# Two halves of the rows as two streams between two attentions

## What was changed

Between the attentions each half goes down its own chain. In VectorE's list the weight's quantisation stands between the maxima of the first four units. Half 1 then gets residual, layer norm and quantisation first, and half 0 follows, interleaved with the second residual and layer norm of half 1. The end of half 0 (normed query, its transpose, projection, high and low part, columns) stands inside the first four units of the second attention. After unit 3 TensorE makes the query columns of half 0, weighs half of the values of half 1, and makes the query scores of unit 4. The split of w2 moves to ScalarE's list inside and behind the second attention, and banks are dealt anew.

```diff
-WARM = {... 'columns': 2, ... 'main_q': 4, 'last': 8}
+WARM = {... 'columns': 4, ... 'main_q': 3, 'first': 4, 'last': 8}
...
 TensorE, between the attentions
+            row_scores(0, 4)
             weigh(0, 1, 0)
             weigh(0, 1, 1).then_inc(s["weighed_ps"], 1)
+            subtract(0, 4)
             turn_weighed(0, 1)
             bias_of_output(0)
+            row_scores(0, 5)
             turn_on(0, 1)
+            subtract(0, 5, (0,))
             project_on(0, 1)
+            subtract(0, 5, (1,))
...
 TensorE, second attention
-            scores(1, 0)
-            pe.wait_ge(s["qa_sb"], 5)
-            for n in range(1, 6):
-                scores(1, n)
+            row_scores(1, 0)
+            keep_warm("first", bank(5))
+            subtract(1, 0)
+            pe.wait_ge(s["qa_sb"], 3)
+            scores(1, 1)
+            turn_query(0)
+            row_scores(1, 2)
+            project_query(0)
+            subtract(1, 2)
+            scores(1, 3)                      # row_scores(1, 3) issues no query scores of unit 4
+            pe.wait_ge(s["lo_q"], 3)
+            query_rows(0)
+            query_spread(spread_hi["q"], hi["q"], 0, "hi_q", False)
+            query_spread(spread_lo["q"], lo["q"], 0, "lo_q", True)
             pe.wait_ge(s["exp_sb"], 20)
             weigh(1, 1, 0).then_inc(s["weighed_first_ps"], 1)
-            scores(1, 6)
-            scores(1, 7)
+            pe.wait_ge(s["qa_sb"], 4)
+            for m in range(2):
+                for j in range(2):
+                    query_score(1, 4, j, m)
             weigh(1, 1, 1).then_inc(s["weighed_ps"], 1)
+            pe.wait_ge(s["qa_sb"], 5)
+            for n in range(4, 8):
+                scores(1, n)
             pe.wait_ge(s["exp_sb"], 24)
             weigh(1, 0, 0)
             pe.wait_ge(s["exp_sb"], 28)
+            pe.wait_ge(s["qo1_in"], 16)
+            bias_of_output(1)
             weigh(1, 0, 1).then_inc(s["weighed_ps"], 1)
...
 ScalarE, second attention
+            exp_unit(1, 0)
+            exp_unit(1, 1, (0,))
+            turned_query(0)
+            exp_unit(1, 1, (1,))
+            high_query(0)
+            exp_unit(1, 2)
+            exp_unit(1, 3)
+            for p in range(2):
+                query_half(0, p)
+            split_high(w2h, w2raw, 0, "w2_in", 16, "w2h_sb")
+            weighed(1, 1)
+            split_piece(2)
+            for n in range(4, 8):
                 exp_unit(1, n)
+                split_piece(n - 1)
             weighed(1, 0)
             turned_on(1, 1)
             turned_on(1, 0)
+            split_piece(7)                    # the last eighth of w2h; signals the fourth quarter
...
 VectorE
             for n in range(6):
                 for j in range(2):
                     maxima(0, n, j)
+                if n < 4:
+                    for _ in range(3 if n < 3 else 1):
+                        next(ffn_weight)
...
+            divide(0, 1)
+            add_bias(0, xin, 0)
+            add_gated(x1, Y[0][1], 0, xin, 1, "y_ps", 1, "x1_sb")
+            centred_rows(1)
+            for _ in range(8):
+                next(quantise[1])
+            divide(0, 0)
+            for _ in quantise[1]:
+                pass
+            biased_rows(1)
+            add_gated(x1, Y[0][0], 0, xin, 0, "y_ps", 2, "x1_sb")
+            centred_rows(0)
+            for _ in query_rest(1):
+                next(quantise[0])
+            for _ in quantise[0]:
+                pass
+            biased_rows(0)
+            rest = query_rest(0)
+            next(rest)
             low_query(1)
...
             for n in range(8):
                 for j in range(2):
                     maxima(1, n, j)
+                    if (n, j) == (3, 0):
+                        low_query(0)
...
 GpSimd (the rest of its list, w2l in four quarters and then the root of lnz, stays)
-            root("lnf")
-            pool.wait_ge(s["ln_rstd"], 2)
-            pool.tensor_tensor(groot[:], rstd["lnf"][:], gate[:, 1:2].to_broadcast([128, 2]), ALU.mult).then_inc(s["root_sb"], 1)
             for q in (1, 0):
-                root_of_half(q)
-            pool.wait_ge(s["lo_q"], 3)
+                root_of_half("lnf", q)
+                pool.wait_ge(s["ln_rstd"], 3 - q)
+                pool.tensor_tensor(groot[:, q:q + 1], rstd["lnf"][:, q:q + 1], gate[:, 1:2], ALU.mult).then_inc(s["root_sb"], 1)
+            for q in (1, 0):
+                root_of_half("lny", q)
```

More of the change, by code:

```diff
@@ L29 @@
 NSEG = 4
-WARM = {'load': 15, 'ctx': 8, 'main_k': 2, 'columns': 2, 'max': 1, 'divide': 3, 'on': 2, 'x1': 3, 'stats': 7, 'stats1': 5, 'root': 3, 'fp6': 3,
-        'xd': 2, 'x2': 2, 'turned': 3, 'main_q': 4, 'last': 8}
+WARM = {'load': 15, 'ctx': 8, 'main_k': 2, 'columns': 4, 'max': 1, 'divide': 3, 'on': 2, 'x1': 3, 'stats': 7, 'stats1': 5, 'root': 3, 'fp6': 3,
+        'xd': 2, 'x2': 2, 'turned': 3, 'main_q': 3, 'first': 4, 'last': 8}
 def columns(widths):
@@ L57 @@
          1: [(half, rg, ts) for half in (1, 0) for ts in ((0, 1), (2, 3)) for rg in (LEFT, RIGHT)]}
[L59 to L63, removed]
+QBANKS = {0: [(0, 1), (2, 7), (0, 1), (2, 7), (0, 1), (2, 0)],
+          1: [(0, 1), (2, 7), (0, 1), (2, 0), (1, 2), (7, 1), (2, 7), (1, 2)]}
+QFREE = {0: [(2 * n - 3, 2 * n - 2) for n in range(5)] + [(7, 9)],
+         1: [(0, 0), (0, 0), (1, 2), (3, 5), (6, 7), (0, 9), (10, 11), (12, 13)]}
+WBANK = {0: {1: 7, 0: 1}, 1: {1: 0, 0: 2}}
 WIDTH = {(0, 1): 64 + 128, (0, 0): 128, (1, 1): S, (1, 0): S}
@@ L189, in program @@
         KMAIN = [bank(2), bank(5)]
[L190 to L201, removed]
+        VALUES = [bank(5), bank(2, S)]
+        TURNED_BV, BIASES = bank(6), [bank(1, 0, 128), bank(4, S, 128)]
+        TURN = {0: {1: bank(2, 0, 128), 0: bank(0, 0, 128)}, 1: {1: bank(7, 0, 128), 0: bank(1, 0, 128)}}
+        Y = {0: {1: bank(2, 128, 128), 0: bank(0, 128, 128)}, 1: {1: bank(5, 0, 128), 0: bank(6, 0, 128)}}
+        FFN = (bank(7, 256, 128), bank(1, 0, 128))
+        TURNED_XD = (bank(7, 128, 128), bank(7, 0, 128))
+        TURNED_XN = (bank(7, 384, 128), bank(2, 128, 128))
+        MAIN_Q = (bank(7, 0, 128), bank(2, 0, 128))
+        COLUMN_Q = {1: (bank(0), bank(6)), 0: (bank(7), bank(7, S))}
         Z = (bank(3, 0, 128), bank(4, 0, 128))
@@ L316, in project_query, with quantised, project_ffn @@
                 pe.matmul(MAIN_Q[q], wnat["q", 1][:], half(xnT[1], q), start=True, stop=True, skip_group_check=True).then_inc(s["q_ps"], 1)
+            def quantised(q):
+                pe.wait_ge(s["xd_sb"], 2 - q)
+                pe.transpose(TURNED_XD[q], xd[:, q * NB:q * NB + NB].rearrange("p n k -> p (n k)"), ident).then_inc(s["xdT_ps"], 1)
+            def project_ffn(q):
+                pe.wait_ge(s["wdT_sb"], 1)
+                pe.wait_ge(s["xdT_sb"], 2 - q)
+                pe.matmul(FFN[q], half(xdT, q), wdT[:], start=True, stop=True, skip_group_check=True).then_inc(s["ffn_ps"], 1)
             def turn_query(q):
@@ L400, in subtract @@
                 eyes = neg_text[:] if (l, q) == (0, 1) else neg_zero[:, 128:] if l == 0 else neg[:]
-                for j in range(2):
+                for j in js:
                     pe.wait_ge(s["max_sb"], 12 * l + 2 * n + j + 1)
@@ L414, in subtract, with row_scores @@
                     last.then_inc(s["sub_ps"], 1)
-            def scores(l, n):
-                late_j = l == 1 and n + 1 >= 6
+            def row_scores(l, n):
+                late = l == 1 or n + 1 == 5
+                ahead = (l, n) != (1, 3)
                 for m in range(4):
@@ L421, in scores @@
                         key_score(l, n, j, m)
-                    for j in range(1 if late_j else 2):
-                        query_score(l, n + 1, j, m)
-                if late_j:
+                    if ahead:
+                        for j in range(1 if late else 2):
+                            query_score(l, n + 1, j, m)
+                if late and ahead:
                     for m in range(4):
                         query_score(l, n + 1, 1, m)
+            def scores(l, n):
+                row_scores(l, n)
                 if l == 0:
@@ L594, in _ @@
             pe.wait_ge(s["neg_set"], 2)
-            for n in range(1, 6):
+            for n in range(1, 4):
                 scores(0, n)
+            row_scores(0, 4)
             pe.wait_ge(s["exp_sb"], 8)
@@ L622, in _ @@
             stack_rows("k", 1, (0, 1))
+            turn_on(0, 0)
             pe.wait_ge(s["wdT_sb"], 1)
-            stack_rows("k", 1, (2, 3))
+            stack_rows("k", 1, (2,))
             pe.wait_ge(s["hi_k"], 2)
             pe.matmul(KMAIN[1], neg_eye, hi["k"][:], start=False, stop=True, skip_group_check=True).then_inc(s["left_k1"], 1)
+            project_on(0, 0)
+            stack_rows("k", 1, (3,))
+            quantised(1)
+            spread_high("k", range(NT))
+            project_ffn(1)
@@ L627, in _ @@
             pe.wait_ge(s["x1_sb"], 2)
-            keep_warm("x1", MAIN)
+            query_rows(1)
```

(85 more changed lines are left out.)

71 lines of the change are left out of this document (28 added, 43 removed).

## What the kernel has to compute

```python
def _layernorm(x, axis=-1, eps=1e-05):
    m = jnp.mean(x, axis=axis, keepdims=True)
    v = jnp.var(x, axis=axis, keepdims=True)
    return (x - m) / jnp.sqrt(v + eps)
...
def _mx_quantize(t, eps=1e-30):
    rows, K = t.shape
    blocks = t.reshape(rows, K // BLOCK_SIZE, BLOCK_SIZE)
    scales = jnp.maximum(jnp.max(jnp.abs(blocks), axis=-1) / FP6_E2M3_MAX, eps)
    q = _nearest_on_grid(blocks / scales[..., None], _GRID)
    return (q, scales)
...
x = x + jnp.tanh(g_xattn[0]) * _L0_xattn_ref(_layernorm(x, axis=-1), ctx_1024, ...)   # masked softmax attention
x = x + jnp.tanh(g_ffn[0]) * _L0_ffn_ref(_layernorm(x, axis=-1), L0_ffn_weight, L0_ffn_bias)  # quantised x @ quantised W.T + bias
x = x + jnp.tanh(g_xattn[1]) * _L1_xattn_ref(_layernorm(x, axis=-1), ctx_1024, ...)   # attention with key bias and key mask
x = x + jnp.tanh(g_ffn[1]) * _L1_ffn_ref(_layernorm(x, axis=-1), ...)                 # router, top 2 of 8 experts, layer norm
```

## Where the time went without the edit

| | |
|---|---|
| median of 3 runs | 95.13 us (95.12 to 95.39) |
| the profiled execution, its own time | 95.05 us |
| its span, slowest core | 93.2 us (cores: 92.3 to 93.2) |
| busy TensorE matmul / VectorE / ScalarE / GpSimd | 85.1 / 63.9 / 58.7 / 44.2 us |
| granted TensorE clock, mean | 0.99 on the slowest core |
| maxima of the second attention (VectorE) | 40.9 to 52.2 us |
| end of the weighing of values, second attention | 55.7 us |
| chain that ended last | begins at 60.5 us; TensorE 24% of the span |

### One profiled run, no edit

One profiled execution on the slowest core, in us unless ns is written; L12 is line 12 of the kernel. 1 busy time (PEld: TensorE's weight loads), 2 busy tenths in 40 slices (PEclk: granted clock), 3 DMA queues, 4 the chain that ended last, 5 costly groups with the idle time before them and its releaser, 6 DMA issues. The chain is left out here.

```text
span 93.2 us, 2384 instructions; the slowest of 8 cores (92.3 to 93.2 us)
## 1 busy us (share of the span) xinstructions
PE 85.1 (91%) x920; PEld 76.2 (82%) x920; DVE 63.9 (69%) x179; ACT 58.7 (63%) x140; POOL 44.2 (47%) x69
## 2 busy tenths in 40 slices
PE   4998999999999989999999998999999999999910
PEld 4985978889969879888888885889999999998900
DVE  5952277899568969378995405644898878898480
ACT  2324366796537997567996834039985998997000
POOL 1899899899000402239999996230000003441330
PEclk9999999999999999999999999999999999999995
DMA  1967699999700000000000000000000000000001
GB/s 18 224 183 211 234 318 318 321 339 299 309 14 4 7 0 4 0 0 0 7 0 0 0 7 0 0 0 0 7 0 0 0 0 0 7 4 0 0 0 56
DMA packets 2671, 6.74 MB, mean 72 GB/s; under 512 B 719, under 2 KB 1616, under 8 KB 2276
## 3 DMA queue, kind: packets, MB, share of 16 engines
q1 hardware_dynamic: 2308, 6.32, 22.6%
q10 hardware_dynamic: 288, 0.19, 0.9%
q0 software_dynamic: 64, 0.08, 0.3%
HBM read 6.46 MB, written 0.13 MB: 71 GB/s over the span
## 5 line engine op out<-in xcount | busy, mean ns | idle before, releaser
L975 DVE TENSOR_REDUCE mxs<-BK 128x2 fp32r<-128x512 f32 (+1 forms) x28 | 17.7, 685 | 2.7 <-PE BK L366 1.3
L279 PE MATMUL BK<-zeros 128*128 128x256 f32 x82 | 16.2, 333 | 1.7 <-DVE zeros L1106 1.2
L786 ACT ACTIVATE P<-BK 128x512 f32<-128x512 f32 (+1 forms) x28 | 14.3, 571 | 3.1 <-PE BK L412 2.9
L279 PEld LDWEIGHTS BK<-zeros 128*128 128x128 f32 x82 | 13.1, 226 | 2.2 <-DVE zeros L1106 1.2
L807 ACT ACTIVATE P<-BK,late 128x256 f32<-128x256 f32 x32 | 12.6, 478 | 1.2 <-PE BK L520 0.9
L1093 DVE TENSOR_TENSOR stacks_sb<-P,stacks_sb 128x512 fp32r<-128x512 f32 x16 | 11.3, 718 | 1.7 <-ACT stacks_sb L813 1.4
L1221 POOL TENSOR_TENSOR w1l<-w1raw,w1h 128x1024 fp32r<-128x1024 f32 x4 | 9.4, 2374 | 3.3 <-DVE lo_q L953 3.3
L545 PE MATMUL BK<-stacks_sb,w2h 128*128 128x256 f32 x32 | 9.4, 294 | 0.2 <-DVE stacks_sb L1093 0.2
L391 PE MATMUL BK<-stacks_sb 32*128 32x128 f32 (+1 forms) x112 | 9.4, 282 | 0.0
L1221 POOL TENSOR_TENSOR w2l<-w2raw,w2h 128x1024 fp32r<-128x1024 f32 x4 | 9.4, 2365 | 0.0
L546 PE MATMUL BK<-stacks_sb,w2l 128*128 128x256 f32 x32 | 8.9, 279 | 0.0
(11 more groups left out here) (240 smaller groups left out, 209.3 us busy)
## 6 DMA issues: line engine op xcount, KB each, us to landing
w1raw<-in_w SPq DMA_DIRECT2D x2, 1024.0 KB, 11.4
w2raw<-in_w SPq DMA_DIRECT2D x1, 2048.0 KB, 17.6
late<-in_late SPq DMA_DIRECT2D x1, 472.0 KB, 7.0
wkv<-in_kv SPq DMA_DIRECT2D x1, 320.0 KB, 9.9
wqo<-in_qo SPq DMA_DIRECT2D x1, 320.0 KB, 10.6
wkv<-in_kv SPq DMA_DIRECT2D x1, 256.0 KB, 5.6
wqo<-in_qo SPq DMA_DIRECT2D x1, 256.0 KB, 6.9
cin<-in_ctx ACTq DMA_DIRECT2D x1, 128.0 KB, 3.1
```

The costliest lines, as they stand in the source:

```text
L279: pe.matmul(dst, zeros[:, 0:128], zeros[:], start=start, stop=True, skip_group_check=True)
L786: act.activation(P[:, at:at + len(ts) * w], bank(kbank(2 * n + j), 0, len(ts) * w), ACT.Exp, scale=SCALE).then_inc(s["exp_sb"], 1)
L975: dve.tensor_reduce(mxs[l][:, q, at:at + len(ts)], BK[:, QBANKS[l][n][j]].rearrange("p (h k) -> p h k", k=keys), AX, ALU.max).then_inc(s[" ...
```

## Expected

Bound by a VectorE, TensorE and ScalarE chain, then maxima alternating with scores, then the root starting the experts, which TensorE paces. 95.1 - 0.7 + 2.2 - 0.3 + 1.2 = 97.5 us, range 95.2 to 99.2.

## Measured

The edit cost 7.0% of the run time.

| | before | after |
|---|---|---|
| median of 6 runs | 95.12 us (94.79 to 95.42) | 102.02 us (100.89 to 103.10) |
| ratio, with 95% interval | | 1.0701 (1.0660 to 1.0742) |
| the profiled execution, its own time | 95.05 us | 100.89 us |
| spans of its cores | 92.3 to 93.2 us | 97.0 to 98.8 us |
| busy TensorE matmul / VectorE / ScalarE / GpSimd | 85.1 / 63.9 / 58.7 / 44.2 us | 87.8 / 65.3 / 59.2 / 45.6 us |

The account below looks back on a forecast made before the run.

Parts of the forecast that it names:

- Half 1's chain brings the first maximum 0.7 us forward: Between the attentions: half 1 no longer waits for half 0's steps, so the second attention's first maximum comes 0.7 us earlier.
- The streams: Between the attentions: the halves' own chains overlap latencies; in the faster case they bring the first maximum 3 us forward.
- A gap of 3.3 us in front of unit 4, which costs 2.2 us: Second attention: VectorE waits some 3.3 us for unit 4's late query scores between units 3 and 4, costing 2.2 us.
- 0.3 us back at the end: End of the second attention: 0.3 us come back because less weighing is left there.
- The root 1.2 us later: Ahead of the experts: GpSimd, busy with w2l's last quarter until 61.0 us, starts the norm's root 1.2 us later.
- The way to a faster kernel: Strongest case for a faster kernel: earlier first maximum, cheaper gap and hidden last quarter, about 93.8 us; chance of faster 0.14.
- the 3 us: Faster case, between the attentions: the first maximum 3 us forward, since half 1's chain waits for nothing of half 0.
- the cheaper gap: Faster case, second attention: the gap at unit 4 costs only 1.5 us.
- the hidden quarter: Faster case, ahead of the experts: GpSimd's last quarter of w2l hides behind a wait.

Follow-up runs that it names:

- the low parts early: Changed kernel with the weight's quantisation back behind the first attention's maxima and w2h's pieces two steps earlier in ScalarE's list; median 99.43 us.

## Review

### Why the prediction was wrong

The main cause of the slower kernel is the second attention: the time from its first maximum to the first division behind it grew by 3.55 us (15.28 to 18.83 us, alike on all eight cores), of 4.9 us that the schedule lost on an undisturbed core (one whose clock stayed up while it worked) and of 6.9 us in all. TensorE worked without a wait through that stretch before. The change brought 2.0 us of products into it that it did not hold before (query rows, transpose and projection of half 0's query, zero products, the output's bias), a new wait of 0.65 us for ScalarE's last exponential, and an order in which the query rows and spreads of half 0 (1.4 us) and two half weighings (1.0 us each) stand ahead of the next query scores, so that VectorE's maxima stood still for 3.3 us. With the low parts early and the quantisation behind the maxima, undisturbed cores ended at 94.8 us; with half 0's queries left out and the weighings back in their old places besides, the stretch shrank by 2.57 us and these cores went to 92.2 us. With the queries left out alone it shrank by only 1.0 us, since TensorE then waited 0.81 us for an exponential ahead of the weighings. So it is what stands in TensorE's list ahead of the next scores, and not just a missing input.

The prediction added 2.4 us to the kernel before, and 6.9 us were measured. Of the 4.5 us missing, 2.0 us lie above the undisturbed cores, where the sum had no term, and 2.5 us are terms of the schedule: 0.58 us at the first maximum, 0.66 us in the maxima, 0.99 us at the end of the attention, and 0.27 us behind it.

Step by step:

- **Half 1's chain brings the first maximum 0.7 us forward: mis-sized.** It came 0.12 us earlier on the core compared, which had started the attentions without delay in both kernels. With the weight's quantisation put back behind the maxima it came 1.16 us earlier, so that move alone cost 1.04 us. The streams gave little. From half 1's first residual sum to its second one it took 6.53 us before and 6.68 us after: half 0's division interrupts half 1's quantisation in VectorE's list (29.41 to 30.29 us), and its transpose then waits in TensorE's list behind products of half 0 and of the keys (30.83 to 31.68 us). The second sum was still 0.92 us earlier than before; 0.80 us of that was lost up to the first maximum, 0.4 us of it since half 1's low query part stands behind half 0's second sum, for which VectorE waits. The prediction had named that place and not priced it.
- **A gap of 3.3 us in front of unit 4, which costs 2.2 us: the gap right, the cost too low.** The gap was 3.32 us. The maxima of the stage took 2.86 us longer; besides the gap there were waits of 0.34 us (half 0's low part, for ScalarE) and 0.16 us that the sum left out, and a maximum took 0.63 us, not 0.62 us.
- **0.3 us back at the end, since less weighing is left: wrong sign.** It cost 0.69 us. Fewer weighings are left there, but ScalarE has a piece of w2h of 0.63 to 0.67 us between every two units' exponentials; its last exponential ended 2.35 us behind the last maximum instead of 1.64 us, and the bias product, 0.64 us from its start to the next, was put between that and the last weighing. These are readings of the timelines: no run took either away.
- **The root 1.2 us later, held back by the last quarter of w2l ahead of it in GpSimd's list: right in size, 1.26 us, but half right in cause.** It is not the order of the list alone that costs. With the root moved ahead, undisturbed cores ended at 97.9 us instead of 97.2 us, as the subtraction then slowed VectorE's norm from 0.6 to 2.6 us. With ScalarE's pieces two steps earlier, so that the subtraction was over in time, and the quantisation back behind the maxima, undisturbed cores ended at 94.8 us.
- **TensorE's clock: the largest step that failed.** The sum was of waits at full clock and came out at 97.5 us; it put what the waits do to the clock at nothing, without a reason. Where TensorE had been busy for only 2.45 of 3.00 us (17 to 20 us), the granted clock then fell from 2.4 to 1.2 GHz for 3.4 us on two of eight cores, and on the profiled slowest core the first division came 1.53 us later than on a core without the fall. Behind the 1.5 us wait for the root it fell on one core, which ended 1.0 us later than its neighbours. The kernel is as slow as its slowest core, and in each of the six executions that was at 98.8 us or more: about 2.0 us of the 6.9 us lie above the undisturbed cores. Nine zero products put into TensorE's waits at 17 to 20 us took the early falls away on all eight cores and brought the ratio to the kernel before from 1.070 to 1.060. The Trainium skill, in "TensorE: Matmul & The Clock Gate" (Part 1, what's actually happening), states that a monitor sets the engine's clock by how busy it has been recently. The traces agree with that in part: with the quantisation between the maxima, five of 16 profiled cores fell in 19 to 27 us where the waits were open and none of 8 where they were filled, but the other 11 had the same waits and kept their clock.

The direction was right, and so were the gap in front of unit 4 and the delay of the root. The range, which ended at 99.2 us, was too low by both parts: with the clock's 2.0 us alone the sum would have been 99.5 us, with the schedule's 2.5 us alone 100.0 us. The way to a faster kernel was given at 93.8 us, but its own terms (95.1 - 3 + 1.5 - 0.3) make 93.3 us, and neither the 3 us nor the cheaper gap nor the hidden quarter came about.

What is open: which of the pieces of w2h and the bias product makes the end of the attention 0.7 us longer; and with the low parts early, no core of the profiled execution fell in clock, yet four runs scattered from 97.75 to 102.38 us. One core of it lost 2.32 us in the first weighing without a releaser in the profile; whether that also made the other runs slow wasn't shown.

### What to carry to other kernels

Before moving work into a stage, look whether the engine that takes it has waits there: TensorE had none in the second attention, so products moved in ahead of the scores delayed them, and with them the maxima behind. A stream is only a stream if it has its own place in every in-order list; two halves in one list wait for each other. And in a kernel on many cores that lives on a full TensorE clock, price a new wait of TensorE twice: its own length, and the chance that the clock falls on any core.

### What the runs showed of the hardware

- **A GpSimd subtraction stops VectorE's tensor_scalar.** In the kernel after, core 2's VectorE has one step of the variance that took 0.17 us in the kernel before:

```profile
62.03 1.42 DVE L958 TENSOR_SCALAR veps_lnz<-mv_lnz 128x2 f32<-128x2 f32 x1
```

  It ends at 63.45 us; the subtraction that was running on GpSimd (61.04 us, 2.38 us long) ends at 63.42 us. With the root ahead, two such steps took 2.62 us instead of 0.61 us. The Trainium skill, in "SBUF — State Buffer" (SBUF: two separate sides), has GpSimd and certain VectorE steps (those in a 2-port mode, or with two inputs in SBUF, the on-chip memory) share a pair of ports as an exclusive lock for a whole instruction, so that the loser blocks; the trace agrees, as the step ended with the subtraction and not after a share of it. Not every step is stopped: the statistics just ahead of it (0.29 and 0.30 us) took as long beside the subtraction as in the kernel before. The row maxima, which read the scores from the accumulator banks, ran at 0.63 to 0.64 us each beside the same subtractions.
- **Waits of TensorE cost more on eight cores than on one.** The late falls (63 to 72 us) were seen on one, three, three, five and eight of eight cores in the kernels where TensorE waits 1.5 to 1.8 us ahead of the experts, and on none in the three where it waits 0.2 to 0.3 us there, the kernel before among them. No single wait was enough by itself: a core that stood for 2.32 us in the first weighing kept its full clock, and so did seven of eight behind the change's 1.5 us.
- **A wait without a releaser at the first weighing.** In the kernels with the quantisation back behind the maxima, TensorE stood for 0.2 to 2.3 us in the first weighing (21 to 23 us) on 2 to 4 of 8 cores, and in the one with zero products on one core, while transfers were still running; the kernel before and the kernel after have none on any core. What it waits for the profile doesn't show.
